# A fused attention block: the split context transposed by transfers instead of TensorE

**Profiler page.** How to read it: one execution, slowest core, us unless ns; L and a number is a source line. 1 busy time by engine, 2 the same in 40 slices (tenths; PEclk the granted TensorE clock), 3 DMA queues, 4 the chain that set the end, 5 groups by cost and what they waited for, 6 DMA issues and landing times.

```text
span 370.4 us, 11920 instructions
## 1 busy us (share of the span) xinstructions
PE 339.8 (92%) x4240; PEld 270.2 (73%) x4240; DVE 288.0 (78%) x857; ACT 247.9 (67%) x636; POOL 236.3 (64%) x393
## 2 busy tenths in 40 slices
PE   7787768999999999999999999999999998889785
PEld 5565456887778787887787887887877886577564
DVE  1357688899988988788888887898789788856643
ACT  1369667897988875977688768866975793251322
POOL 2240758465378567876688859866786576684480
PEclk9589699999999999999999999999999999999999
DMA  6583265752110210030012112000010001000000
GB/s 192 154 287 86 64 124 159 147 93 85 33 37 16 76 50 10 16 81 24 25 36 59 41 35 80 7 19 3 9 44 18 3 2 31 2 0 18 0 2 29
DMA packets 33337, 20.32 MB, mean 55 GB/s; under 512 B 12704, under 2 KB 32384, under 8 KB 33280
## 3 DMA queue, kind: packets, MB, share of 16 engines
q1 hardware_dynamic: 32832, 19.18, 19.6%
q10 hardware_dynamic: 448, 0.39, 0.4%
HBM read 18.47 MB, written 1.10 MB: 53 GB/s over the span
## 4 chain that ended last, share of the span: by engine, by line
PE 61%; POOL 15%; DVE 10%; issue 6%; ACT 3%; DMA 2%; SPq 1%; DVEq 0%; POOLq 0%; ACTq 0%
PE p_pt L559 6%; PE p_s L544 4%; PE p_r L781 2%; PE p_ct L504 2%; PE p_r L637 2%; PE p_r L587 2%; PE p_o L576 2%; PE p_s L546 2%; PE p_s L545 2%; PE p_kv L528 2%; PE p_kv L516 2%; PE p_r L606 2%; POOL c L1868 1%; POOL w_t L1936 1%; PE p_o L578 1%
## 5 line engine op out<-in xcount | busy, mean ns | idle before, releaser
L1077 ACT ACTIVATE prob_raw<-sm,neg_max 128x257 f32<-128x257 f32 x128 | 64.5, 505 | 3.6 <-DVE neg_max L1379 3.4
L1379 DVE CUSTOM_DVE_ANT_0 sm<-p_s,mask_b 128x257 f32<-128x257 f32 x128 | 51.8, 419 | 10.8 <-PE p_s L546 8.3
L1356 DVE SCALAR_TENSOR_TENSOR p_lo<-p_pt,p_hi 128x512 f16<-128x512 f32 x64 | 43.9, 686 | 5.0 <-ACT p_hi L1043 4.8
L1043 ACT ACTIVATE p_hi<-p_pt 128x512 f16<-128x512 f32 x64 | 37.9, 592 | 14.1 <-PE p_pt L559 13.9
L559 PE MATMUL p_pt<-ident,prob_raw 128*128 128x128 f32 x256 | 40.0, 279 | 2.4 <-DVE p_lo L1356 1.9
L1868 POOL TENSOR_TENSOR c<-ctx_s,c 128x384 f16<-128x384 f32 x32 | 29.8, 930 | 17.1 <-ACT c L1043 17.0
L559 PEld LDWEIGHTS p_pt<-ident,prob_raw 128*128 128x128 f32 x256 | 27.8, 141 | 6.3 <-issue 3.9
L1401 DVE COPY o_raw<-p_o 32x64 f32<-32x64 f32 x128 | 27.4, 214 | 5.2 <-PE p_o L578 2.1
L576 PE MATMUL p_o<-v_s,p_hi 128*128 128x64 f16 x256 | 29.2, 194 | 1.3 <-DVE p_lo L1356 1.3
L1043 ACT ACTIVATE c_t<-p_ct 128x768 f16<-128x768 f16 x32 | 25.8, 805 | 5.9 <-PE p_ct L504 5.8
L578 PE MATMUL p_o<-v_s,p_lo 128*128 128x64 f16 x256 | 29.1, 194 | 0.0
(11 more groups left out here) (304 smaller groups left out, 1200.1 us busy)
## 6 DMA issues: line engine op xcount, KB each, us to landing
ctx_s<-in_ctx SPq DMA_DIRECT2D x32, 192.0 KB, 2.6
mask_b<-mask_dram SPq DMA_DIRECT2D x32, 64.2 KB, 3.1
w_n<-in_w SPq DMA_DIRECT2D x2, 1024.0 KB, 8.4
qkvff_n<-in_qkvff SPq DMA_DIRECT2D x1, 1280.0 KB, 6.8
xq<-in_x SPq DMA_DIRECT2D x8, 128.0 KB, 2.0
xr<-in_x SPq DMA_DIRECT2D x8, 128.0 KB, 2.7
out<-qkvff_n SPq DMA_DIRECT2D x8, 128.0 KB, 2.5
vl<-vl_dram SPq DMA_DIRECT2D x4, 224.0 KB, 6.1
```

The source lines that it names most:

```text
L1043: return nc.scalar.activation(o, i, ACT.Copy, scale=scale)
L1077: nc.scalar.activation(prob[:, par, g, :], sm[:, g, :], ACT.Exp, bias=neg_max[:, g:g + 1], scale=-1.0, accum_out=sums[:, b, g:g + 1]).then ...
L1356: return v.scalar_tensor_tensor(out=o, in0=x, scalar=scale, in1=high, op0=ALU.mult, op1=ALU.subtract)
L1379: v.tensor_tensor_reduce(sm[:, g, :], p_s[half][:, 0:M], mask_b[:, b, :], -(HD ** -0.5), HUGE, ALU.add, ALU.min, neg_max[:, g:g + 1]).then ...
```

**Starting point.**

- time, median of 3 runs: 372.52 us (372.05 to 373.54)
- profiled execution, its own time: 373.25 us
- its span: 370.4 us
- TensorE products busy: 339.8 us (92%)
- TensorE weight loads busy: 270.2 us (73%)
- VectorE busy: 288.0 us (78%)
- ScalarE busy: 247.9 us (67%)
- GpSimd busy: 236.3 us (64%)
- load of one context, 192 KB, issue to landing: 2.6 us
- chain that ended last: TensorE 61%, GpSimd 15%, VectorE 10%, issue 6%, ScalarE 3%, DMA 2%

**Task.**

```python
def xattn(x, context, mask, Wq, Wk, Wv, Wo):          # x is normed; 16 heads of 16
    q, k, v = x @ Wq, context @ Wk, context @ Wv      # split by head
    scores = einsum('bhid,bhjd->bhij', q, k) * scale  # masked
    return (softmax(scores) @ v) @ Wo
...
def attn(x, ...):                                     # 16 heads
    y = einsum('bhts,bhsd->bhtd', (q @ k^T) * decay, v)
    y = group_norm(y) * gn_w + gn_b
    y = silu(x @ w_gated^T + b_gated) * y
    return x + gelu(ff) @ w_ff^T + y @ w_proj^T + b_proj
```

**Patch.** The six TensorE transposes of a context and the copy out of PSUM are replaced by one SBUF-to-SBUF transposing transfer on SyncE's queue. It waits for the two halves of the split and for the values of the context two before. The large weights `qkvff`, `w1` and `w2` are loaded from ScalarE's program. The split of the key and value weights is done in two pieces instead of one. The gates and the value spread of tiles 6 and 7 run on ScalarE instead of GpSimd. The warm-up runs 24 filler products and then eight times 4, where it ran 36. The orders of all engines are laid out anew; some stages run one step later, so the loops end at T + 4.

```diff
+            def transpose_context(t, b):
+                n, par = 4 * t + b, b % 2
+                sp.wait_ge(sem("hi_done"), n + 1)
+                sp.wait_ge(sem("lo_done"), n + 1)
+                need(sp, sem("v_done"), n - 1)
+                sp.dma_start_transpose(c_t[:, par, :, :, :].rearrange("p j k n -> p (j k) n"),
+                                       c_16[:, par, :, :].rearrange("p j n -> p (j n)")
+                                       ).then_inc(sem(f"ct_in{par}"), 16)
...
-                keep_busy(36)
+                keep_busy(24)
+
+            def keep_warm(k):
+
+                keep_busy(4)
...
-            def context_transposed(t, b):
-                n, par = 4 * t + b, b % 2
-                pe.wait_ge(sem("hi_done"), n + 1)
-                pe.wait_ge(sem("lo_done"), n + 1)
-                need(pe, sem("ct_ready"), n)
-                if n == 0:
-                    pe.wait_ge(sem("ident16_ready"), 1)
-                for j in range(2):
-                    for k in range(3):
-                        at = 384 * j + P * k
-                        last = nc.tensor.transpose(p_ct16[:, at:at + P], c_16[:, par, j, P * k:P * k + P], ident16[:, :])
-                last.then_inc(sem("ct_done"), 1)
-
             def keys(t, b):
                 n, par = 4 * t + b, b % 2
-                pe.wait_ge(sem("ct_ready"), n + 1)
+                pe.wait_ge(sem(f"ct_in{par}"), 16 * (n // 2 + 1))
                 if n == 0:
-                    pe.wait_ge(sem("wkv_split"), 2)
+                    pe.wait_ge(sem("wk_in"), 66)
...
             def context_high(t, b):
                 n, par = 4 * t + b, b % 2
                 act.wait_ge(sem(f"ctx_in{b}"), 16 * (t + 1))
-                need(act, sem("ct_done"), n - 1)
+                need(act, sem(f"ct_in{par}"), 16 * (n // 2))
                 copy(c_16[:, par, :, 0:CC], ctx_s[:, b, :, :]).then_inc(sem("hi_done"), 1)
-
-            def context_taken(t, b):
-                n, par = 4 * t + b, b % 2
-                act.wait_ge(sem("ct_done"), n + 1)
-                need(act, sem("v_done"), n - 1)
-                copy(c_t[:, par, :, :, :].rearrange("p j k n -> p (j k n)"), p_ct16[:, 0:768]
-                     ).then_inc(sem("ct_ready"), 1)
...
+            def gates(u):
+                act.wait_ge(sem("gate_ready"), u + 1)
+                act.wait_ge(sem("y_t_ready"), u)
+                act.wait_ge(sem("gate_w_ready"), u)
+                act.wait_ge(sem("gate_o_ready"), u)
+                act.wait_ge(sem("constants_ready"), 5)
+                for h in range(2):
+                    last = copy(gate_w[:, h, :], gate[:, h, :], gn_w2[:, h:h + 1])
+                last.then_inc(sem("gate_w_ready"), 1)
+                for h in range(2):
+                    last = copy(gate_o[:, h, :], gate[:, h, :], gn_b2[:, h:h + 1])
+                last.then_inc(sem("gate_o_ready"), 1)
+
+            def v_blocks(u):
+                act.wait_ge(sem("vr_ready"), u + 1)
+                act.wait_ge(sem("y_done"), u)
+                act.wait_ge(sem("vbd_ready"), u)
+                act.wait_ge(sem("masks_in"), 32)
+                for b in range(TB):
+                    last = copy(vbd[:, :, b, :], vr[:, :].rearrange("p (g n) -> p g n", g=G), batch_mask[:, b:b + 1])
+                last.then_inc(sem("vbd_ready"), 1)
...
+            def load_qkvff():
+                act.dma_start(rms[:, :], d["rms"].rearrange("(k p) -> p k", p=P)).then_inc(sem("w_in0"), 16)
+                act.dma_start(qkvff_n[:, :, :], d["qkvff"].rearrange("(k p) n -> p k n", p=P)).then_inc(sem("w_in0"), 16)
+
+            def load_ffn():
+                act.dma_start(w1_n[:, :, :], d["w1"].rearrange("(k p) n -> p k n", p=P)).then_inc(sem("w_in2"), 16)
+                act.dma_start(w2_n[:, :, :], d["w2"].rearrange("(k p) n -> p k n", p=P)).then_inc(sem("w_in2"), 16)
```

More of the change, by code:

```diff
@@ new lines, in _ @@
+                (load_mask, 2, 2): [(load_xr, 0), (load_xq, 4)],
+                (load_mask, 2, 3): [(transpose_context, 2, 3)],
+                (transpose_context, 3, 1): [(load_xq, 5)],
+                (load_context, 5, 3): [(transpose_context, 4, 3)],
+                (load_mask, 5, 2): [(store, 0)],
+                (load_mask, 5, 3): [(load_mask, 6, 0), (load_context, 6, 3), (transpose_context, 5, 3)],
+                (transpose_context, 6, 0): [(load_xr, 4), (load_context, 7, 1), (store, 1)],
@@ L450, in _ @@
+                (transpose_context, 6, 1): [(load_context, 7, 2), (load_mask, 6, 1)],
+                (load_context, 7, 0): [(transpose_context, 6, 2), (load_mask, 7, 0), (load_mask, 6, 3)],
+                (transpose_context, 7, 0): [(load_mask, 7, 2)],
+                (transpose_context, 7, 1): [(store, 2), (store, 3), (load_mask, 7, 3), (load_xr, 5)],
+                (transpose_context, 7, 2): [(load_xr, 6)],
             }
@@ L458, in step @@
                 run(load_mask, t, 2)
+                run(transpose_context, t, 2)
+                run(transpose_context, t, 3)
+                run(store, t - 20)
                 run(load_xq, t + 2)
@@ L463, in step @@
                 run(load_mask, t, 3)
-            for t in range(-2, T + 2):
+                run(transpose_context, t + 1, 0)
+                run(transpose_context, t + 1, 1)
+            for t in range(-2, T + 20):
                 step(t)
@@ L525, in values @@
                 pe.wait_ge(sem("k_lo_ready"), n + 1)
+                if n == 0:
+                    pe.wait_ge(sem("wv_in"), 66)
                 for j in range(2):
@@ L869, in _ @@
             warm_up()
+            keep_warm(0)
+            keep_warm(1)
+            keep_warm(2)
+            keep_warm(3)
+            keep_warm(4)
+            keep_warm(5)
+            keep_warm(6)
+            keep_warm(7)
             last_transposed()
@@ L912, in _ @@
[L912 to L915, removed]
+                (keys, 3, 3): [(ACCff, 0)],
+                (Ha, 0): [(values, 4, 0)],
+                (scores, 4, 2, 3): [(probs_transposed, 4, 1, 1)],
+                (VR, 2): [(scores, 4, 3, 2)],
+                (probs_transposed, 4, 2, 1): [(values, 5, 0)],
@@ L916, in _ @@
+                (Ha, 1): [(scores, 5, 0, 0), (scores, 5, 0, 1)],
+                (O2, 1): [(scores, 5, 0, 2), (scores, 5, 0, 3)],
                 (ST, 2): [(scores, 5, 1, 0)],
-                (XT, 6): [(context_transposed, 5, 3)],
                 (probs_transposed, 5, 0, 1): [(scores, 5, 1, 2)],
-                (scores, 5, 1, 3): [(context_transposed, 6, 0)],
-                (YT, 2): [(scores, 5, 2, 0), (scores, 5, 2, 1), (keys, 5, 3)],
+                (scores, 5, 1, 3): [(attend, 5, 0, 0)],
@@ L926, in _ @@
[L926 to L929, removed]
+                (T3, 2): [(attend, 5, 1, 0)],
+                (VR, 3): [(scores, 5, 3, 2), (probs_transposed, 5, 2, 0)],
+                (Ha, 2): [(values, 6, 0)],
+                (scores, 6, 0, 1): [(probs_transposed, 5, 2, 1), (T2, 3)],
@@ L935, in _ @@
+                (keys, 6, 2): [(probs_transposed, 6, 0, 1)],
                 (scores, 6, 1, 3): [(ACCff, 3), (YT, 3), (values, 6, 2)],
                 (scores, 6, 2, 1): [(ACC, 3)],
-                (probs_transposed, 6, 1, 0): [(keys, 6, 3), (TR, 4), (attend, 6, 0, 1), (scores, 6, 2, 2),
-                                              (scores, 6, 2, 3)],
+                (probs_transposed, 6, 1, 0): [(keys, 6, 3), (TR, 4)],
+                (attend, 6, 0, 1): [(scores, 6, 2, 2)],
                 (GA, 4): [(probs_transposed, 6, 1, 1)],
@@ L947, in _ @@
[L947 to L952, removed]
-                                              (probs_transposed, 7, 1, 0)],
@@ L954, in _ @@
[L954 to L959 removed]
+                (T3, 3): [(keys, 7, 0), (scores, 6, 3, 2), (attend, 6, 1, 0)],
@@ new lines, in _ @@
+                (scores, 6, 3, 3): [(Ha, 3)],
+                (probs_transposed, 6, 2, 1): [(attend, 6, 2, 0)],
+                (Hb, 3): [(scores, 7, 0, 0), (scores, 7, 0, 1)],
+                (probs_transposed, 6, 3, 0): [(scores, 7, 0, 2), (attend, 6, 2, 1), (O2, 3)],
+                (keys, 7, 1): [(ST, 4)],
+                (scores, 7, 0, 3): [(attend, 6, 3, 0), (Y, 4), (OT, 5)],
+                (scores, 7, 1, 0): [(attend, 6, 3, 1), (WO, 5), (probs_transposed, 7, 0, 0)],
+                (YT, 4): [(scores, 7, 1, 3), (keys, 7, 2)],
@@ new lines, in _ @@
+                (TR, 5): [(probs_transposed, 7, 0, 1), (attend, 7, 0, 0), (values, 7, 2), (QK, 5)],
+                (GA, 5): [(probs_transposed, 7, 1, 0), (scores, 7, 2, 0), (scores, 7, 2, 1), (T3, 4)],
+                (FFN, 5): [(keys, 7, 3)],
+                (VR, 5): [(probs_transposed, 7, 1, 1), (scores, 7, 2, 2)],
+                (Ha, 4): [(attend, 7, 0, 1), (scores, 7, 2, 3), (scores, 7, 3, 0)],
+                (T2, 5): [(values, 7, 3), (attend, 7, 1, 0), (attend, 7, 1, 1), (probs_transposed, 7, 2, 0)],
@@ L960, in _ @@
+                (O2, 4): [(probs_transposed, 7, 2, 1), (scores, 7, 3, 1)],
```

(102 more changed lines are left out.)

299 lines of the change are left out of this document (109 added, 190 removed).

**Outcome.** New time over old: 1.0405, so slower.

The changed kernel takes 388.15 us (median of 4 runs, 385.47 to 390.12) against 372.92 us before (now 4 runs, 372.05 to 373.54): a ratio of 1.0405, with a 95% interval of 1.0321 to 1.049. It is slower by some 15 us. The changed kernel's profiled execution is its fastest one, 385.47 us with a span of 383.7; so the two traces show 13.3 us of the loss, and the rest lies in executions that have no trace.

The account below looks back on a forecast made before the run. The prediction took TensorE to bound the middle, about four fifths of the kernel, with a chain through GpSimd towards the end. Its sum, 13 - 3 + 1 + 2 = 13 us off, gave 359 us, between 350 and 372; faster 0.82.

Parts of the forecast that it names:

- TensorE bounds the middle, so 12 to 14 of the 16.7 us of transposes come off: Middle, 160 to 200 us: TensorE busy 39.95 of 40 us; removing 192 transposes (16.7 us) takes 12 to 14 us off.
- VectorE takes over; 3 us are given back: Middle: with the transposes gone VectorE becomes about 90% busy; 3 us given back for waits on it.
- The first keys move some 2 us earlier; 1 us counted: Start: a transfer can start near 6 us, once the split is done; 1 us counted, as query projection is needed too.
- Twenty more filler products in the start cost nothing: Start: twenty more filler products fall where TensorE waits anyhow; counted as nothing.
- Gates and value spread on ScalarE bring 2 us at the end: Near the end: off GpSimd's chain, on ScalarE idle two thirds of the time, they save 2 us for two tiles.
- A transposing transfer of up to 6 us would be hidden; slower only if each held the queue or the DMA engines for over 11 us: Each context: transfer unpriced from the trace; plain 192 KB load lands in 2.6 us, transposed tiles double-buffered; slower 0.12.
- The 11 us per context: Whole kernel: the time taken as available per context, within which even a 6 us transfer would be hidden.
- 385 us for a slower kernel: Strongest way to slower: 32 transfers, in line with mask and context loads, set the pace at 12 us each; slower 0.12.

**Why the prediction was wrong.**

The forecast was 359 us, faster by 13; measured were 388.15 us, slower by 15.2. The main cause: the transposed contexts became transfers in SyncE's one in-order queue, which also carries masks, contexts and most weights, and in the first 90 us, while that queue and the DMA engines are loaded most (DMA share 0.5 to 0.6 in the kernel before, 0.1 to 0.2 later), the transfers arrive late and hold up what stands behind them. Put alone into the kernel before, in one placement, they took it from 372.4 to 383.9 us. In the changed kernel with its loads put right (first masks ahead of the vectors, large weights back in SyncE's queue), leaving out all transfers from the third context on took it from 379.9 to 368.9 us; by the traces 3.8 us of this stand ahead of every transfer left out, and the rest of the way differs by 8.8 us. The second cause is the new order of the loads, which made the first mask late: putting it right, with the transfers left in, brought 388.2 down to 379.9 us.

The steps one by one:

- *TensorE bounds the middle, so 12 to 14 of the 16.7 us of transposes come off.* This is the step of the benefit that failed. With the transposes and copies left out and nothing put in their place, the kernel before took 367.8 us: 5.1 us less, of which 2.3 fell between contexts 4 and 31. Three readings were wrong. TensorE was full in 26 of the 40 slices of the page, about two thirds of the span and not four fifths. The 16.7 us is the time during which a transpose was under way, overlapped with other products; without 180 of the 192 the busy time fell by 7.3 us. And being shown busy for 39.95 of 40 us did not mean that TensorE set the pace: without the transposes it was still shown busy for 39.65 of the same 40 us, and the pace from context 4 on moved by 1% (235.0 to 232.7 us). What does set that pace no run shows; that four engines with in-order lists hand work to each other, so that easing one moves little, is a reading.
- *VectorE takes over; 3 us are given back.* Its busy share came out as forecast, 35.87 of 40 us between 160 and 200 us (34.43 before). That waits on it cost 3 us is not shown.
- *The first keys move some 2 us earlier; 1 us counted.* In the changed kernel the copy of the first context's keys started 2.5 us later, at 23.9 us instead of 21.4. The mechanism was right by itself: with only the transfers changed it started at 18.8 us. What the forecast left out is that `qkvff` on ScalarE's program delays the value weights to 14.1 us, and that the twelve loads of the vectors slide behind a transfer for whose split the queue stood still for 5.2 us, so that the first mask was issued at 24.8 us, not 17.4, and landed at 33.0, not 20.4. VectorE waited 7.9 us for it.
- *Twenty more filler products in the start cost nothing.* Not tested alone. The changed kernel with its loads put right and without transfers has them all, and the copy of its first keys started at 19.6 us, 1.8 earlier than the kernel before.
- *Gates and value spread on ScalarE bring 2 us at the end.* Nothing came off there. From the keys of context 31 to the end the kernel before took 74.8 us, the changed kernel 76.4, and the changed kernel with its loads put right 75.8. On the chain itself the two stages did shrink, from 4.5 us on GpSimd (1.89, 0.61 and 0.62 for tile 6, 0.62 and 0.75 for tile 7) to 1.8 us on ScalarE (0.49, 0.68 and 0.58 for tile 6), but other stages took their place. The end of the new orders came out at least 1.0 us longer; the move of these stages was not tested alone.
- *A transposing transfer of up to 6 us would be hidden; slower only if each held the queue or the DMA engines for over 11 us.* This is the step of the cost that failed, by giving the transfers no price at all. In the median a transfer takes 1.2 us of the queue and lands after 2.8. From context 8 on it was nearly hidden: up to context 31, transfers cost 0.3 us in the old orders (208.1 against 207.8 us without transposes or transfers), 1.5 us with the loads put right and 2.6 us in the changed kernel. But a mean over a kernel is not a price in its busiest stretch: there a transfer waits for the issues ahead of it, issued in up to 4.0 us and landed up to 7.4 us after issue in the changed kernel. The windows of the kernel before showed that stretch: DMA share 0.61 from 40 to 80 us, against 0.11 in the middle. The 11 us per context were also the whole span divided by 32; in the middle contexts follow each other every 8.7 us. The forecast named 385 us for a slower kernel, near the measured time, but that is luck: its way there, every one of the 32 too slow, did not occur; a handful of them at the wrong time were enough.

How the loss divides between the two causes depends on which is taken away first. Taking the loads first gives 388.2 - 8.2 - 11.0 = 368.9 us; taking the transfers first gives 388.2 - 5.6 - 13.7 = 368.9 us, as behind the late mask up to context 8 nothing was gained without them. In both, the first two transfers stay in the queue, and the second is the one behind which the vectors and the mask stood, so part of what the loads are charged with is a transfer's as well. The end, 368.9 us, is 3.6 below the kernel before, where the old orders without transposes stood 5.1 below.

Two pages of the Trainium skill bear on this. "DMA: Bandwidth & Descriptors", in the section "Issuing engines are not separate DMA queues", says that transfers started by different engines run on the same 16 DMA engines and interleave; by that rule moving the large weights to ScalarE's program saves SyncE's issue time and no more. The traces agree that the loads still share: the value weights on SyncE's queue landed from 12.1 to 14.1 us with `qkvff` on ScalarE's program, and from 8.5 to 9.8 us with it behind them in SyncE's queue. "Advanced Engine Details and Errata" of the Trainium skill, in "X-Bar Transpose (TRN2)", holds that a transposing transfer is as fast as a plain one. In the time to land the trace agrees in the median, 2.8 us for a transfer of six 128x128 float16 blocks (192 KB) against 3.3 us for a 192 KB load in the same kernel. In the time of the DMA engines it does not, and the measurement decides: between 100 and 300 us a 256-byte packet of a transfer took 26 ns and a 768-byte packet of a context's load 43 ns, so that the 768 packets of a transfer take 1.2 us of all 16 engines and the 256 of a load 0.7 us.

Open is how much of the loss in the first 90 us is waiting in the queue and how much is sharing the DMA engines, since no run kept one and took the other away. Both are there: with only the transfers changed, one whose data were ready at 22.0 us was issued at 28.5, and then took 6.8 us to land while the DMA engines were shown full. Other places in the queue for the transfers, and issuing them from ScalarE's program, were not tried.

**What to carry to other kernels.**

Price a step that is moved to the DMA queue in the stretch where the queue is fullest, not by its median: look at what stands ahead of it and behind it in the list, for in an in-order queue a transfer that waits for its data holds back every load after it (5.2 us here, ahead of the first mask). Don't take the busy time of a group on TensorE as what its removal will save; leave the work out in one run and measure the ceiling, which here was 5 us where 13 had been counted. When loads move to another engine's program, they still compete with the small loads that are needed first.

**What the runs showed of the hardware.**

A transposing transfer of 192 KB costs SyncE's sequencer 1.21 us in quiet stretches, against 0.33 to 0.57 us for a plain load there, and behind large loads up to 4.0 us in the changed kernel and 5.0 with its loads put right. With 32 of them the kernel's DMA packets went from 33337 to 58936, which is 800 packets per transfer: 768 of 256 bytes and 32 of 4. The packets of 256 bytes took 26 ns each in the quiet stretch, 9.9 bytes per ns, against 17.7 for the 768-byte packets of the contexts. Between 90 and 300 us the share of the DMA engines rose from 0.13 to 0.28, and there this cost little: with only the transfers changed, the kernel took 214.4 us from context 7 to 31, against 213.6 with neither transposes nor transfers and 216.2 before.
